# Moving one VectorE copy from odd to even units, and lifting two GpSimd waits, in a cross-attention stage

## The chip, the core and the metric

The kernel runs on one core of a Trainium2 chip. A core has TensorE (PE; PEld is its weight load), VectorE (DVE), ScalarE (ACT), GpSimd (POOL) and the queue that issues DMAs (SP). Each engine works through its own list of instructions in order; engines meet at semaphores, which one instruction raises and another waits for. The metric is device microseconds of one execution, as the median of three runs.

## The reference, cut to what matters

The whole program is a two-layer decoder over 4 sequences of 256 tokens of width 256: six sublayers (A to F here), each followed by a residual add and a layer norm. The change lies in the fifth, E, a cross-attention with latent keys and a rotary part:

```
kv_c = kv @ W_kvc                       # 64 wide
q_c = q @ W_dq                          # 96 wide
q_nope = (q_c @ W_uq)  per head;  q_rope = rope(q_c @ W_qr) per head
k_nope = (kv_c @ W_uk) per head;  k_rope = rope(kv_c @ W_kr)
scores = (q_nope . k_nope + q_rope . k_rope) * scale
good = (k_ids <= seg) & (k_ids >= seg - 8)
attn = softmax(where(good, scores, -1e30))
out = concat_heads(attn @ v) @ W_o      # 16 heads
x = layernorm(x + out)
```

## The kernel before

Stages A to F run one after the other; each engine has its own function for each stage, with its order written out by hand. In stage E the weights of keys and values are folded beforehand, so that for each head a 128-row query (64 rows rotary, 64 rows in the latent space) meets a 128-row key, and the values are the 64-row latents.

The 16 heads go in 8 pairs `p`. A pair has 8 units `u`: batch `u // 2`, head `u % 2` of the pair. The count over all is `n = 8 * p + u`. Each engine has a function `body(p, par, first, look)` for one pair; `e_loop` calls it for the first pair, for six pairs in a loop of two, and for the last pair (`look` false: there is no next pair to prepare). What each does in unit `u`, in this order:

- PE: the scores of unit `u + 2` (L1130, `score`; 4 matmuls); while `u < 6`, chunk `u` of the next pair's query projection (L1118, `chunk`; 2 matmuls); in even units `values(n - 1)` (L1147), the product of the weights of units `n - 2` and `n - 1` with the latents; then `turn(n)` (L1138), the transposes of unit `n`, which wait for DVE's `e_nd` (normalised).
- DVE: `unit_max(n + 1)` (L1237, L1240: adds the mask, takes the row maximum from PSUM); `norm(n)` (L1246 reciprocal, L1250 two multiplications in SBUF), which raises `e_nd`; in some units `out_evac` (L1261), the copy of a finished `values` from PSUM to `cT`, which waits for `e_pv`; in units 0, 1, 3, 4 `rope` (L1231), the product of a chunk with cosines or sines for the next pair.
- ACT: the exponentials of unit `n + 1` (L1205); in units 2 and 5 the two copies of an absorbed chunk (L1198, L1199); the copy of the transposes of unit `n` to SBUF (`PT`, L1220), for which `values` waits.
- POOL: for each half `n` of the next pair's tokens two adds (L1310 into `QA`, L1315 into `QB`) of the cosine and the sine product, and then the copies of the weights of the pair after that (L1301, L1302).

Each engine's instructions run strictly in the order of this list, so a wait in the middle of DVE's unit holds up its next `unit_max` and `norm`. The functions that the change touches:

Of the kernel before, what the change touches and what calls it, by code (L numbers as in the profile page):

```python
# [57 lines left out]
def decoder(nc, t):  # L58

    with ExitStack() as ctx:  # L60
# [154 lines left out]
        S = {}  # L215
# [50 lines left out]
        def tail_dve(dve, st, residual, nb=4):  # L266
            s = tails[st]

            def stats(i):
                dve.wait_ge(s["out"], i + 1)  # L270
                residual(i, bank[i % nb], resid[:, i % 4, :]).then_inc(s["res"], 1)
                dve.wait_ge(s["res"], i + 1)
                dve.bn_stats(bnst[:, i, :], resid[:, i % 4, :]).then_inc(s["mv"], 1)
                dve.wait_ge(s["mv"], 2 * i + 1)
                dve.bn_aggr(mv[:, i, :], bnst[:, i, :]).then_inc(s["mv"], 1)  # L275

            def norm(i):
                dve.wait_ge(s["rs"], i + 1)
                dve.tensor_scalar(xtok[:, i, :], resid[:, i % 4, :], mv[:, i, 0:1], rstd[:, i:i + 1],
                                  ALU.subtract, ALU.mult).then_inc(s["xn"], 1)  # L280

            for i in range(NT):
                if i >= 2:
                    norm(i - 2)
                stats(i)
            norm(NT - 2)
            norm(NT - 1)
# [89 lines left out]
        def bcast(tab, reps):  # L377
            return tab[:, :].unsqueeze(1).broadcast_to([P, reps, SEQ])
# [711 lines left out]
        def e_loop(eng, body):  # L1090
            body(0, 0, True, True)
            with eng.Fori(0, PAIRS // 2 - 1) as r:
                body(2 * r + 1, 1, False, True)
                body(2 * r + 2, 0, False, True)
            body(PAIRS - 1, 1, False, False)
# [129 lines left out]
        def stage_e_dve(dve):  # L1225
            def rope(p, par, c, wait):
                n, w = c // 3, c % 3
                dve.wait_ge(S["e_pj"], 6 * p + c + 1)
                if wait is not None:
                    dve.wait_ge(S["e_sum"], wait)  # L1230
                dve.tensor_tensor(ropeT[n][w][:, :].rearrange("p (r n) -> p r n", r=2),  # L1231
                                  bank[c % 2][:, :].rearrange("p (r n) -> p r n", r=2),
                                  bcast((cos_t, sin_t)[w], 2), ALU.mult).then_inc(S["e_dv"], 1)

            def unit_max(n, u):
                dve.wait_ge(S["e_s"], n + 1)
                dve.memset(spare[:, u % 4:u % 4 + 1], 0.0)  # L1237
                for s in range(2):
                    c = slice(s * SEQ, (s + 1) * SEQ)
                    ins = dve.tensor_tensor_reduce(E4[u % 4][:, c], bank[2 + u % 2][:, c], band[:, 2 * (u // 2) + s, :],  # L1240
                                                   1.0, 3.0e38, ALU.add, ALU.min, nmax[:, u % 4, s:s + 1])
                ins.then_inc(S["e_mx"], 1)

            def norm(n, u):
                dve.wait_ge(S["e_ex"], n + 1)
                dve.reciprocal(rec[:, u % 4, :], sums[:, u % 4, :]).then_inc(S["e_n"], 1)  # L1246
                dve.wait_ge(S["e_n"], n + 1)
                for s in range(2):
                    c = slice(s * SEQ, (s + 1) * SEQ)
                    ins = dve.tensor_scalar(E4[u % 4][:, c], E4[u % 4][:, c], rec[:, u % 4, s:s + 1], None, ALU.mult)  # L1250
                ins.then_inc(S["e_nd"], 1)

            for c in (0, 1, 3, 4):
                rope(0, 0, c, None)
            dve.wait_ge(S["k_pool"], 3 * NT + 2)
            unit_max(0, 0)

            def out_evac(m, b):

                dve.wait_ge(S["e_pv"], m + 1)  # L1260
                dve.tensor_copy(cT[:, ds(m * SEQ, SEQ)], bank[6 + b % 2][:, 0:SEQ]).then_inc(S["e_z"], 1)  # L1261

            def body(p, par, first, look):
                for u in range(8):
                    n = 8 * p + u
                    if look or u < 7:
                        unit_max(n + 1, (u + 1) % 8)
                    norm(n, u)
                    if u % 2 == 1 and not (first and u == 1):
                        out_evac(4 * p + u // 2 - 1, (u // 2 + 3) % 4)  # L1270
                    if look and u in (0, 1, 3, 4):
                        rope(p + 1, 1 - par, u, 2 * p + u // 3 + 1)

            e_loop(dve, body)
            out_evac(4 * PAIRS - 1, 3)

            def residual(i, bk, r):
                return dve.tensor_tensor(r, bk[:, 0:D], xtok[:, i, :], ALU.add)

            tail_dve(dve, "E", residual)  # L1280
# [16 lines left out]
        def stage_e_pool(pool):  # L1297
            def weights(p, par):
                if not isinstance(p, int) or p >= 2:
                    pool.wait_ge(S["e_pj"], 6 * (p - 1))  # L1300
                pool.tensor_copy(wE[par][:, 0:2, :], wqr[:, :, ds(p, 1), :].rearrange("p w a n -> p w (a n)"))  # L1301
                pool.tensor_copy(wE[par][:, 2, :], aW[:, ds(p, 1), :].rearrange("p a n -> p (a n)")).then_inc(S["e_w"], 1)  # L1302
                pool.wait_ge(S["e_w"], p + 1)

            def add(p, par, n):
                c = slice(n * 512, (n + 1) * 512)
                pool.wait_ge(S["e_dv"], 4 * p + 2 * n + 2)
                if not (isinstance(p, int) and p == 0):
                    pool.wait_ge(S["e_nd"], 8 * p - 5 + 3 * n)
                pool.tensor_tensor(QA[par][0:KVC, c], ropeT[n][0][0:KVC, :], ropeT[n][1][0:KVC, :],  # L1310
                                   ALU.add).then_inc(S["e_half"], 1)
                pool.wait_ge(S["e_half"], 2 * p + n + 1)
                if not (isinstance(p, int) and p == 0):
                    pool.wait_ge(S["e_nd"], 8 * p - 4 + 3 * n)
                pool.tensor_tensor(QB[par][KVC:P, c], ropeT[n][0][KVC:P, :], ropeT[n][1][KVC:P, :],  # L1315
                                   ALU.add).then_inc(S["e_sum"], 1)
                pool.wait_ge(S["e_sum"], 2 * p + n + 1)

            pool.wait_ge(S["f_as"], 2)
            weights(0, 0)  # L1320
            weights(1, 1)
            add(0, 0, 0)
            add(0, 0, 1)
            with pool.Fori(0, PAIRS // 2 - 1) as r:
                for x in range(2):
                    add(2 * r + 1 + x, 1 - x, 0)
                    add(2 * r + 1 + x, 1 - x, 1)
                    weights(2 * r + 2 + x, x)
            add(PAIRS - 1, 1, 0)
            add(PAIRS - 1, 1, 1)  # L1330
# [396 lines left out]
```

## Time and profile before

| what | value |
|---|---|
| median of 3 runs | 946.4 us (944.93 to 946.84) |
| profiled execution | 946.4 us |
| its span in the profile | 944.5 us |
| PE busy over the span | 886.1 us (94%) |
| DVE busy | 563.3 us (60%) |
| ACT busy | 419.1 us (44%) |
| POOL busy | 114.0 us (12%) |
| chain that ended last | PE 89%, DVE 5%, ACT 3%, issue 2%, DMA 1% |

The span is the time between the first and the last instruction that the profile records; the execution has 1.9 us around it. A busy share is an average over all stages. The chain that ended last is followed back from the last instruction: what stands on it took its time from the total, what does not was hidden. Times in the timeline are microseconds from the span's start.

### The profile page before, as it was taken

To read this page: it belongs to the slowest core of one execution; us is meant where nothing else is said; L and a number is where in the kernel's file an instruction comes from. 1 tells how busy PE (TensorE), PEld (TensorE's weight loads), DVE (VectorE), ACT (ScalarE), POOL (GpSimd) and SP (SyncE) were. 2 spreads that over 40 slices of the span, in tenths; PEclk is the share of its full clock that TensorE was granted. 3 is DMA by queue.
4 is the path that set the end of the run, shared out by engine and by line. 5 is a ranking of instruction groups with operands and counts; after the bars stand their busy time and mean duration, and the time that the engine had idled before them with its cause. 6 is when DMAs were issued, how large, how long until landed. Compare 5 with 4: busy or idle time off the path is not lost.

```text
span 944.5 us, 14823 instructions
## 1 busy us (share of the span) xinstructions
PE 886.1 (94%) x5024; PEld 593.3 (63%) x5024; DVE 563.3 (60%) x1836; ACT 419.1 (44%) x1050; POOL 114.0 (12%) x177
## 2 busy tenths in 40 slices
PE   6899999787799999999999999999999999999996
PEld 4555554364358587777777767885666666784553
DVE  4578787477845455454545444214777777546765
ACT  2467676316430344444444443003776777413221
POOL 1000000021102820000000000113222322020101
PEclk9999999798799999999999999999999999999998
DMA  9500000010200001010010000002000000000000
GB/s 325 211 2 1 1 1 2 5 52 0 90 1 1 18 18 34 17 33 17 17 33 17 22 12 1 0 1 112 1 1 0 0 0 0 2 1 0 11 12 22
DMA packets 8493, 25.83 MB, mean 27 GB/s; under 512 B 1824, under 2 KB 4256, under 8 KB 7456
## 3 DMA queue, kind: packets, MB, share of 16 engines
q1 hardware_dynamic: 8448, 25.23, 7.7%
q8 instruction: 28, 0.46, 0.2%
q14 instruction: 17, 0.14, 0.0%
HBM read 24.18 MB, written 1.05 MB: 27 GB/s over the span
## 4 chain that ended last, share of the span: by engine, by line
PE 89%; DVE 5%; ACT 3%; issue 2%; DMA 1%; POOL 0%; SPq 0%; POOLq 0%; DVEq 0%; ACTq 0%
PE bank L917 12%; PE bank L1357 7%; PE bank L490 7%; PE bank L923 6%; PE bank L963 6%; PE bank L1130 5%; PE bank L1118 4%; PE bank L520 4%; PE bank L1147 3%; PE bank L464 3%; PE bank L1138 3%; PE bank L1154 3%; PE bank L865 3%; PE bank L955 3%; PE bank L941 3%; PE bank L855 2%
## 5 line engine op out<-in xcount | busy, mean ns | idle before, releaser
L917 PE MATMUL bank<-xT,wD 128*128 128x512 f32 x256 | 120.1, 593 | 1.1 <-ACT att L1006 1.1
L293 POOL TENSOR_SCALAR vareps<-mv 128x1 f32<-128x1 f32 x48 | 13.4, 279 | 701.6 <-DVE mv L275 612.8
L1013 ACT ACTIVATE E<-E,nmax 128x128 f32<-128x128 f32 (+1 forms) x128 | 57.1, 447 | 77.3 <-DVE nmax L1049 77.3
L628 ACT ACTIVATE att<-bank 128x1024 f32<-128x1024 f32 x64 | 65.5, 1023 | 56.1 <-PE bank L490 56.1
L1066 DVE COPY big<-bank 128x256 f32 (+1 forms) x64 | 27.1, 424 | 103.5 <-PE bank L956 103.4
L642 DVE TENSOR_REDUCE rope_t<-bank 128x4 f32<-128x1024 f32 x64 | 78.0, 1221 | 13.7 <-PE bank L482 13.7
L1357 PE MATMUL bank<-big,xT 128*128 128x512 f32 x160 | 72.6, 596 | 0.0
L302 ACT COPY xT<-bank 128x256 f32<-128x256 f32 x32 | 11.9, 372 | 126.9 <-PE bank L248 126.9
L917 PEld LDWEIGHTS bank<-xT,wD 128*128 128x128 f32 x256 | 46.2, 190 | 34.4 <-issue 31.6
L1130 PE MATMUL bank<-keys,att 128*128 128x256 f32 x256 | 65.8, 380 | 0.2 <-DVE nmax L1240 0.2
L1029 ACT COPY PT<-bank 128x384 f32<-128x384 f32 x64 | 30.5, 477 | 78.4 <-PE bank L947 78.4
L923 PEld LDWEIGHTS bank<-wD,xT 128*128 128x128 f32 x512 | 62.0, 192 | 2.0 <-issue 0.5
L923 PE MATMUL bank<-wD,xT 128*128 128x128 f32 x512 | 62.2, 275 | 0.0
L490 PE MATMUL bank<-E,PT 32*128 32x256 f32 x352 | 52.6, 414 | 8.1 <-ACT att L628 3.6
L490 PEld LDWEIGHTS bank<-E,PT 32*128 32x128 f32 x352 | 34.1, 192 | 36.2 <-issue 25.6
L963 PE MATMUL bank<-woD,big 128*128 128x256 f32 x256 | 56.6, 379 | 0.0
L1220 ACT COPY PT<-bank 128x512 f32<-128x512 f32 x64 | 37.1, 582 | 38.0 <-PE bank L1138 37.6
L963 PEld LDWEIGHTS bank<-woD,big 128*128 128x128 f32 x256 | 48.0, 190 | 6.2
L1118 PE MATMUL bank<-att,wE 96*128 96x512 f32 x96 | 48.9, 595 | 1.1 <-ACT att L1193 0.7
L482 PE MATMUL bank<-PT,E 32*128 32x256 f32 x352 | 48.5, 404 | 1.4 <-DVE rope_t L642 1.4
L1357 PEld LDWEIGHTS bank<-big,xT 128*128 128x128 f32 x160 | 28.6, 190 | 29.6 <-issue 29.0
L1130 PEld LDWEIGHTS bank<-keys,att 128*128 128x128 f32 x256 | 43.8, 191 | 4.4 <-issue 1.1
(219 smaller groups left out, 1838.2 us busy)
## 6 DMA issues: line engine op xcount, KB each, us to landing
wD<-in_wD SPq DMA_DIRECT2D x16, 384.0 KB, 3.1
big<-in_wF SPq DMA_DIRECT2D x1, 2560.0 KB, 8.6
big<-in_woE SPq DMA_DIRECT2D x1, 2048.0 KB, 17.9
woD<-in_woD SPq DMA_DIRECT2D x1, 2048.0 KB, 8.2
xT<-in_xT SPq DMA_DIRECT2D x1, 1024.0 KB, 5.0
keys<-in_wqk SPq DMA_DIRECT2D x1, 1024.0 KB, 7.0
woD<-in_ctxtok SPq DMA_DIRECT2D x2, 512.0 KB, 9.0
big<-in_ctxT SPq DMA_DIRECT2D x1, 1024.0 KB, 9.3
```

What stands on the lines that cost most here:

```text
L482: return pe.matmul(bank[2 * (n % 2) + jj][:, (1 - w) * SEQ:(2 - w) * SEQ], QM[r % 3][rows, w, qt * P:(qt + 1) * P], KM[r % 3][rows, w, :], ...
L490: return pe.matmul(bank[4 + jj][:, w * SEQ:(w + 1) * SEQ], KM[r % 3][rows, w, kt * P:(kt + 1) * P], QM[r % 3][rows, w, :], start=True, sto ...
L520: ins = pe.matmul(bank[7][32 * j:32 * j + 32, :], VO[:, 2 * b + kt, GRP * g + j, :], et(r, kt)[:, j * 512:(j + 1) * 512], start=(kt == 0), ...
L628: act.activation(et(r, kt)[:, pair * 1024:(pair + 1) * 1024], bank2[2][:, :], ACT.Exp).then_inc(S["a_ex"], 1)
L642: dve.tensor_reduce(mpad[r % 2][qt].rearrange("p (i d) -> p i d", d=HD0)[:, 4 * pair:4 * pair + 4, 0], bank2[n % 2][:, :].rearrange("p (i ...
L917: ins = pe.matmul(bk[:, :], wD[par][:, c % 2, k, :], xT[:, k, (c // 2) * 512:(c // 2) * 512 + 512], start=(k == 0), stop=(k == KD - 1))
L923: ins = pe.matmul(bk[:, i * P:(i + 1) * P], xT[:, k, tt * P:(tt + 1) * P], wD[par][:, 2, k, :], start=(k == 0), stop=(k == KD - 1))
L963: ins = pe.matmul(out, zT[:, h * TOK + i * P:h * TOK + (i + 1) * P], woD[:, h, :], start=(h == 0), stop=(h == HEADS - 1))
L1013: ins = act.activation(E2[b % 2][:, c], E2[b % 2][:, c], ACT.Exp, scale=-1.0, bias=nmax[:, b, s:s + 1], accum_out=sums[:, b, s:s + 1])
L1118: pe.matmul(bank[c % 2][:, :], wE[par][:, which, :], qc[:, n * 512:(n + 1) * 512], start=True, stop=True).then_inc(S["e_pj"], 1)
L1130: ins = pe.matmul(bank[2 + x][:, s * SEQ:(s + 1) * SEQ], q[par][:, tt * P:(tt + 1) * P], key[:, b * SEQ:(b + 1) * SEQ], start=True, stop=True)
L1357: ins = pe.matmul(bank[m % 4][:, :], xT[:, k, i * P:(i + 1) * P], wF[:, k, c * 512:(c + 1) * 512], start=(k == 0), stop=(k == KD - 1))
```

## The change

Two edits in stage E. On DVE, `out_evac` stands in even units instead of odd ones: in each even unit `u` (but not in the first unit of the first pair) the copy that stood in unit `u + 1` comes right after `norm` of unit `u`. What is copied, and how often, is the same. On POOL, the two waits for `e_nd` ahead of the adds go; the adds then wait only for their two rope products (`e_dv`), and the second for the first.

```diff
@@ stage_e_dve, body
                     norm(n, u)
-                    if u % 2 == 1 and not (first and u == 1):
+                    if u % 2 == 0 and not (first and u == 0):
                         out_evac(4 * p + u // 2 - 1, (u // 2 + 3) % 4)
                     if look and u in (0, 1, 3, 4):
                         rope(p + 1, 1 - par, u, 2 * p + u // 3 + 1)
@@ stage_e_pool, add
                 pool.wait_ge(S["e_dv"], 4 * p + 2 * n + 2)
-                if not (isinstance(p, int) and p == 0):
-                    pool.wait_ge(S["e_nd"], 8 * p - 5 + 3 * n)
+
                 pool.tensor_tensor(QA[par][0:KVC, c], ropeT[n][0][0:KVC, :], ropeT[n][1][0:KVC, :],
                                    ALU.add).then_inc(S["e_half"], 1)
                 pool.wait_ge(S["e_half"], 2 * p + n + 1)
-                if not (isinstance(p, int) and p == 0):
-                    pool.wait_ge(S["e_nd"], 8 * p - 4 + 3 * n)
                 pool.tensor_tensor(QB[par][KVC:P, c], ropeT[n][0][KVC:P, :], ropeT[n][1][KVC:P, :],
                                    ALU.add).then_inc(S["e_sum"], 1)
```

## Rows read from the trace of the kernel before

**Rows 1.** Chain of work that ended last, 640 to 830: shares by line.
```profile
by line: PE bank L1130 25.6%; PE bank L1118 21.7%; PE bank L1147 17.4%; PE bank L1138 15.7%; PE bank L1154 7.8%; ACT att L1199 2.4%; ACT att L1198 2.1%; ACT PT L1220 1.8%; PE bank L1100 1.0%; issue 1.0%; PE bank L963 0.7%; PE bank L248 0.5%
```

**Rows 2.** One pair: length, then busy time and instructions of each engine, PEclk.
```profile
699.20:719.95 20.75, 20.32 (x110) 13.11 (x108) 15.91 (x73) 14.90 (x44) 5.70 (x6) 1.00 0.00 1
```

**Rows 3.** Waits of stage E: who, for whom; us in total, times, longest.
```profile
PE bank L1147 <- ACT PT L1220: 3.0, 7, 0.4
```

**Rows 4.** Timeline of that pair on PE: start, us, engine, line, operation.
```profile
699.20 0.66 PE L1138 MATMUL bank<-ident,E 128*128 128x128 f32 x4
...
701.42 0.60 PE L1138 MATMUL bank<-ident,E 128*128 128x128 f32 x4
...
703.68 1.08 PE L1147 MATMUL bank<-PT,kvtok 128*64 128x256 f32 x8
...
704.69 0.66 PE L1138 MATMUL bank<-ident,csg 128*128 128x128 f32 x4
...
710.19 0.66 PE L1138 MATMUL bank<-ident,E 128*128 128x128 f32 x4
...
714.31 1.08 PE L1147 MATMUL bank<-PT,kvtok 128*64 128x256 f32 x8 [0.43 <-ACT PT L1220]
...
715.33 0.66 PE L1138 MATMUL bank<-ident,csg 128*128 128x128 f32 x4
...
716.68 0.60 PE L1138 MATMUL bank<-ident,csg 128*128 128x128 f32 x4
...
719.95 0.66 PE L1138 MATMUL bank<-ident,E 128*128 128x128 f32 x4
```

**Rows 5.** Timeline of the same pair on DVE.
```profile
698.40 0.69 DVE L1231 TENSOR_TENSOR rope_t<-bank,cos_t 128x512 f32<-128x512 f32 x1 [0.71 <-PE bank L1118]
...
699.01 0.42 DVE L1240 CUSTOM_DVE_ANT_0 csg<-bank,band 128x256 f32<-128x256 f32 x1
...
699.90 0.62 DVE L1250 TENSOR_SCALAR E<-E,rec 128x256 f32<-128x256 f32 x2
...
702.24 0.42 DVE L1240 CUSTOM_DVE_ANT_0 csg<-bank,band 128x256 f32<-128x256 f32 x1
...
703.12 0.62 DVE L1250 TENSOR_SCALAR csg<-csg,rec 128x256 f32<-128x256 f32 x2
...
704.55 0.95 DVE L1250 TENSOR_SCALAR csg<-csg,rec 128x256 f32<-128x256 f32 x2
...
711.31 0.42 DVE L1261 COPY big<-bank 128x256 f32 x1
...
711.75 0.42 DVE L1240 CUSTOM_DVE_ANT_0 csg<-bank,band 128x256 f32<-128x256 f32 x1
...
712.69 0.61 DVE L1250 TENSOR_SCALAR csg<-csg,rec 128x256 f32<-128x256 f32 x2
```

**Rows 6.** Timeline of the last pair's end, PE and DVE.
```profile
815.10 1.08 PE L1147 MATMUL bank<-PT,kvtok 128*64 128x256 f32 x8
...
816.12 1.09 PE L1138 MATMUL bank<-ident,csg 128*128 128x128 f32 x8
816.23 0.42 DVE L1261 COPY big<-bank 128x256 f32<-128x256 f32 x1 [1.90 <-PE bank L1147]
...
817.05 3.62 PE L1154 MATMUL bank<-uW,big 128*128 128x256 f32 x16
```

**Rows 7.** Timeline of the same pair on ACT and POOL.
```profile
703.04 0.51 ACT L1205 ACTIVATE csg<-csg,nmax 128x256 f32<-128x256 f32 x1 [0.40 <-DVE nmax L1240]
...
703.82 1.27 POOL L1310 TENSOR_TENSOR att<-rope_t 64x512 f32<-64x512 f32 x1 [9.04 <-DVE csg L1250]
...
704.16 0.58 ACT L1198 COPY att<-bank 64x512 f32<-64x512 f32 x1
...
712.61 0.58 ACT L1198 COPY att<-bank 64x512 f32<-64x512 f32 x1 [0.15 <-PE bank L1118]
...
713.68 0.58 ACT L1220 COPY PT<-bank 128x512 f32<-128x512 f32 x1
```

## Prediction

> **What bounds the kernel now.** I read the chain of waits first, cut to stage E, because both edits lie there. Its list by line [rows 1] is TensorE's four loops (scores, projection chunks, values, transposes) with some 6% from ScalarE's copies; no VectorE and no GpSimd line stands in it. One pair of heads from the windows [rows 2] says the same: 20.75 us, of which PE is busy 20.32, DVE 15.91, POOL 5.70, at a granted clock of 1.00. The missing 0.43 us is one wait per pair: `values` of unit 6 for ScalarE's copy of the transposes of unit 5; the view of waits has it 7 times, 3.0 us in total [rows 3]. So PE sets the time, and VectorE is hidden only because it runs ahead. How far ahead, the timeline tells: PE starts the transposes of unit 2 at 704.69 [rows 4], and DVE's `norm`, which they need, has ended at 703.12 + 0.62 = 703.74 [rows 5], 0.95 earlier. This lead is what the first edit touches.
>
> **Edit 1, the copy moved to even units.** The copy of unit `u` waits for `values(n - 1)`, which PE issues in its own even unit, right ahead of `turn(n)`. In unit 2 these values run from 703.68 to 704.76 [rows 4], a whole us after `norm` of unit 2 has ended. In an odd unit the copy found them long done; in an even unit DVE stops there until PE has caught up, and the lead is gone. Behind the waiting copy on DVE stand `rope` (units 0 and 4), `unit_max(n + 2)` and `norm(n + 1)`, and PE's `turn(n + 1)` waits for that `norm`.
>
> I price this for one pair from the start of the even unit's transposes, `turn(n)` = 0. Steps on DVE: the copy starts at 0.11 (816.23 against 816.12 [rows 6], the one kind of place where the old kernel's copy did wait; the same row starts 0.05 after the values end, and I take 0.05 for a signal); the next operation 0.44 after the copy's start (711.31 to 711.75 [rows 5]); after a `rope` `unit_max` starts 0.61 later (698.40 to 699.01); from the start of `unit_max` to the two multiplications 0.94 (711.75 to 712.69), or 0.89 (699.01 to 699.90); these take 0.62. On the other side stands what PE does from `turn(n)` to `turn(n + 1)` now [rows 4]: with a chunk between 2.22 (699.20 to 701.42), without 1.35 (715.33 to 716.68).
> - Unit 0 (a rope follows): 0.11 + 0.44 + 0.61 + 0.89 + 0.62 + 0.05 = 2.72 against 2.22: PE stands 0.5 us. Six pairs, as the first pair has no copy there: 3.0.
> - Unit 2 (no rope): 0.11 + 0.44 + 0.94 + 0.62 + 0.05 = 2.16 against 2.22: nothing. The chunk covers it with 0.06 to spare.
> - Unit 4 (a rope): again `turn(5)` 0.5 late. But what comes late next is ScalarE: `unit_max(6)` now starts at 0.11 + 0.44 + 0.61 = 1.16, its exponential 0.80 later (702.24 [rows 5] to 703.04 [rows 7]), the absorbed copies 1.12 after that (703.04 to 704.16), the copy of the transposes 1.07 later (712.61 to 713.68), and the values of unit 6 another 0.63 later (714.31 [rows 4]): 4.78, where they stand at 714.31 - 710.19 = 4.12 now. The loss is 0.66, in which the 0.5 of `turn(5)` is contained; seven pairs: 4.6.
> - Unit 6 (no rope, but no chunk in unit 7 either): 2.16 against 1.35: 0.81; seven pairs: 5.7.
> - Last pair: no chunks at all, so units 0, 2 and 4 have unit 6's sequence, 3 x 0.81. In unit 6 both transposes run together today and the output projection follows 0.93 after their start (816.12 to 817.05 [rows 6]); `norm(7)` now stands behind the copy, with no maximum, and I take 0.9. Together 3.3.
>
> Sum: 3.0 + 4.6 + 5.7 + 3.3 = 16.6 us. Nothing is gained against it: the copies are as many as before, and the output projection, which needs `cT`, does not wait for a copy that would come earlier.
>
> What of this the old trace does not show is a mid-loop wait of `out_evac`. From below it is 0 (the values are done, or the lead grows back inside the unit), from above the sums just made; I take the sums, because the rows of unit 2 put the values' end 1.02 us behind `norm`.
>
> **Edit 2, POOL's waits gone.** The first add of a half now starts as soon as the second rope product is there. For tokens 0 to 511 it starts today behind `norm(2)` (703.82 [rows 7]) and lies on top of `norm(3)`, whose two multiplications then take 0.95 instead of 0.62 [rows 5] and end 0.41 after the add does (705.09 to 705.50). It moves on to `norm(2)`. By the steps above, rope 1 ends at 2.67 + 0.69 = 3.36 after `turn(0)`, the add runs from about 3.44 to 4.71, `norm(2)` ends at 5.12, and `turn(2)` is due at 5.49 + 0.5 = 5.99: hidden, with 0.87 to spare, so 0. For the other half rope 4 ends at 0.55 + 0.69 = 1.24 after `turn(4)`; the add from 1.32 to 2.59 meets the multiplications of `norm(5)`, which would start at 2.05; they end at 3.00 instead of 2.67. That is 0.33 more on `turn(5)`, but ScalarE's chain to 4.78 covers it: from `turn(5)` at 3.05 PE is at the values 1.39 later (701.42 to 703.68 less the chunk of 0.87, the difference of 2.22 and 1.35 [rows 4]), at 4.44. So 0 again. The two weight copies that POOL issues behind the adds come earlier too and can meet `norm(6)`; `turn(6)` needs that only 1.02 after the values' start (714.31 to 715.33 [rows 4]), at 5.80, so these also cost 0. A gain from the second edit has no place either: the slowed `norm(3)` is not on the chain, and no score waits for an add. From above it costs what rival B says.
>
> **Result.** The profiled execution took 946.4, which is also the median: 946.4 + 16.6 = 963.0. Its own range is 960 to 968: signals of 0.15 (the wait on PE at 712.61 [rows 7]) in place of 0.05 add some 0.1 at three places of each pair, 2 us in all, and unit 2 could then start to cost as well.
>
> **Rivals.**
> - **B, the second add gets between the two halves of `norm`, 974 us.** The old adds wait for a `norm` each, so the trace has no two adds in a row against one `norm`. Now the second add follows the first at once. If it takes its turn after the first multiplication, `norm(5)` ends one add later: 2.80 + 1.27 + 0.35 = 4.42, PE reaches the values at 4.42 + 0.05 + 1.39 = 5.86, 1.74 instead of 0.66 behind today: 7.6 more over seven pairs. Likewise `norm(2)` would end at 6.54 against 5.99, 0.6 for six pairs: 3.6. 963.0 + 11.2 = 974.2. For it speaks that the slowed `norm(3)` did wait for the add's end; against it that the second multiplication there followed the first without a gap.
>   The Trainium skill ("SBUF — State Buffer", section "Who interferes with whom") says that VectorE in a two-port mode and GpSimd shut each other out for a whole instruction, whoever issues first. By this rule each order is possible at each meeting, and the outcome is B's 974 if the add is the earlier one. The slowed `norm(3)`, 0.95 against 0.62, agrees with the rule for the order that it shows.
> - **C, DVE recovers its lead where a rope stood, 955 us.** Today DVE idles 0.71 us ahead of rope 0 [rows 5] because its chunk is late; if waits of units 0 and 4 only swallow such idle time, units 6 and the last pair are left: 5.7 + 3.3 = 9.0. Against it: the idle time lies before the copy's new place, not behind it.
> - **D, not slower, 943 to 946 us.** The one mechanism is that `values(n - 1)` are done before `norm(n)` ends, in all units; then the copy waits for nothing, an earlier add lets `norm(3)` run its 0.62, and at best PE's waits for ScalarE go as well, 3.0 us [rows 3]: 943.4. It decides where the values' end comes before 703.74 in unit 2; it is at 704.76. PE would have to run a us earlier against DVE than it does.
>
> **How the numbers follow.** Forecast 0.63, B 0.20, C 0.10, D 0.07. The range goes from C's 955 to a little over B's 974, so 955 to 976; D and the outer edges of B and C are left out. A measurement of this kernel can tell some 0.2%, 1.9 us, from no change: D splits into 0.03 faster and 0.04 the same; all others are slower, 0.93.
>
> **What would show it.** In the changed trace `out_evac` (L1261) must wait for `values` in nearly every even unit, not twice; PE's transposes (L1138) must wait for DVE's L1250 mostly in units 1, 5 and 7 by 0.5 to 0.9, little in unit 3; the pair should last about 22.7 us (20.75 + 0.5 + 0.66 + 0.81); VectorE lines must appear in the chain of stage E. Adds (L1310, L1315) should stand back to back, and the multiplications under them at some 0.95; a `norm(5)` of 2 us or more would be B. I am wrong if the pair stays below 21.2 us, or if PE's new idle time has another releaser than L1250 and, in unit 6, the copy to `PT`.

## The result, and the profile after

The changed kernel takes 971.5 us (median of four runs, 966.2 to 972.3) against 946.6 us for the kernel before in its four runs: a ratio of 1.0254, 95% interval 1.0216 to 1.0292. It is slower by 24.9 us. The forecast was 963.0; the time lies inside its range of 955 to 976, outside the likeliest case's own 960 to 968, and next to rival B's 974.

The profiled execution took 971.8 us (span 968.8), 25.4 more than that of before. The chain that ended last, by engine, from the page of the changed kernel, answers to the page's row of before (PE 89%, DVE 5%):

```profile
PE 81%; DVE 11%; issue 4%; ACT 1%; DMA 1%; POOL 0%; SPq 0%; DVEq 0%; POOLq 0%; ACTq 0%
```

VectorE is on the chain now. The waits of stage E (who waits for whom; us in total, times, longest) say where:

```profile
DVE big L1261 <- PE bank L1147: 45.5, 31, 5.2
PEld bank L1138 <- DVE E L1250: 28.4, 17, 2.6
...
PEld bank L1138 <- DVE csg L1250: 15.5, 23, 1.0
PE bank L1138 <- DVE E L1250: 15.4, 15, 1.8
...
PE bank L1138 <- DVE csg L1250: 5.6, 10, 0.7
```

The copy (L1261) waits for the values 31 times out of 32. PE's transposes (L1138) wait for VectorE's multiplications (L1250) 25 times, 15.4 + 5.6 = 21.0 us; the PEld rows are waits of the same kind seen from the weight load, and are not added. The wait of [rows 3], the values for ScalarE, is no longer among those of PE.

The timeline of PE over one pair, from the transposes of unit 4 to those of the next unit 4; it answers to [rows 4]:

```profile
716.74 0.66 PE L1138 MATMUL bank<-ident,E 128*128 128x128 f32 x4
...
720.88 0.66 PE L1138 MATMUL bank<-ident,E 128*128 128x128 f32 x4 [1.75 <-DVE E L1250]
...
723.34 0.66 PE L1138 MATMUL bank<-ident,csg 128*128 128x128 f32 x4
...
725.47 0.66 PE L1138 MATMUL bank<-ident,csg 128*128 128x128 f32 x4 [0.61 <-DVE csg L1250]
...
729.10 0.66 PE L1138 MATMUL bank<-ident,E 128*128 128x128 f32 x4
...
731.85 0.66 PE L1138 MATMUL bank<-ident,E 128*128 128x128 f32 x4 [0.36 <-DVE E L1250]
...
735.29 0.66 PE L1138 MATMUL bank<-ident,csg 128*128 128x128 f32 x4
...
737.51 0.60 PE L1138 MATMUL bank<-ident,csg 128*128 128x128 f32 x4
...
740.79 0.66 PE L1138 MATMUL bank<-ident,E 128*128 128x128 f32 x4
```

The differences of these starts are the lengths of the units, and they are the ruler of everything below. This pair lasts 24.05 us instead of 20.75 (23.74 where no loop branch lies at its end). Unit 5's transposes wait 1.75 us for VectorE, unit 7's 0.61, unit 1's 0.36. The biggest of these waits, on VectorE and GpSimd:

```profile
716.96 0.42 DVE L1261 COPY big<-bank 128x256 f32 x1 [1.09 <-PE bank L1147]
717.31 0.68 DVE L1231 TENSOR_TENSOR rope_t<-bank,sin_t 128x512 f32<-128x512 f32 x1
...
718.07 1.26 POOL L1309 TENSOR_TENSOR att<-rope_t 64x512 f32<-64x512 f32 x1 [7.02 <-DVE rope_t L1231]
...
718.80 2.02 DVE L1250 TENSOR_SCALAR E<-E,rec 128x256 f32<-128x256 f32 x2
...
719.41 1.26 POOL L1312 TENSOR_TENSOR att<-rope_t 64x512 f32<-64x512 f32 x1
```

The two multiplications of `norm(5)` start at 718.80 under the first add (718.07 to 719.33) and end at 720.82, 0.15 after the second add (719.41 to 720.67). They take 2.02 us in place of 0.62 [rows 5]. Each taken by itself:

```profile
718.80 0.69 DVE L1250 TENSOR_SCALAR E<-E,rec 128x256 f32<-128x256 f32 x1
...
719.40 1.42 DVE L1250 TENSOR_SCALAR E<-E,rec 128x256 f32<-128x256 f32 x1
719.41 1.26 POOL L1312 TENSOR_TENSOR att<-rope_t 64x512 f32<-64x512 f32 x1
```

The first one ends 0.15 after the first add. The second one and the second add start within 0.01 us of each other, and it is the multiplication that takes 1.42 instead of some 0.35, while the add keeps its 1.26. All 14 meetings of this kind in this profile (`norm(2)` and `norm(5)` of seven pairs) look the same.

### The profile page after: what moved, and what is told of

It reads as the page before. It is cut to its first block, busy times and chain, and to the rows that moved or that the text cites. A ratio compares the mean times of both kernels' runs of the same rounds, so it can differ in the third digit from the quotient of the medians.

```text
span 968.8 us, 14796 instructions
## 1 busy us (share of the span) xinstructions
PE 892.6 (92%) x5024; PEld 593.0 (61%) x5024; DVE 579.1 (60%) x1836; ACT 423.9 (44%) x1050; POOL 113.9 (12%) x177
## 4 chain that ended last, share of the span: by engine, by line
PE 81%; DVE 11%; issue 4%; ACT 1%; DMA 1%; POOL 0%; SPq 0%; DVEq 0%; POOLq 0%; ACTq 0%
PE bank L917 11%; PE bank L1354 7%; PE bank L490 7%; PE bank L923 6%; PE bank L963 6%; PE bank L520 3%; PE bank L464 3%; PE bank L1130 3%; PE bank L1154 3%; PE bank L865 3%; PE bank L1147 3%; PE bank L955 3%; PE bank L941 3%; PE bank L1118 3%; PE bank L1138 2%
```

## The experiments

All times stand against the kernel before on the same chip, run beside them: 945.0 us for the first four, 945.5 for the last four. For each kernel the table gives the lengths of the units as PE shows them: the time in us from the start of one unit's transposes to the next, in the fourth pair (which ends ahead of no loop branch). They are differences of rounded starts, good to 0.01.

| kernel | 0-1 | 1-2 | 2-3 | 3-4 | 4-5 | 5-6 | 6-7 | 7-0 |
|---|---|---|---|---|---|---|---|---|
| before | 2.22 | 3.28 | 2.22 | 3.27 | 2.22 | 2.92 | 1.36 | 3.27 |
| changed | 2.75 | 3.44 | 2.22 | 3.28 | 4.13 | 2.47 | 2.13 | 3.32 |
| copy alone | 2.75 | 3.32 | 2.22 | 3.27 | 2.73 | 3.09 | 2.13 | 3.33 |
| waits alone | 2.22 | 3.79 | 2.22 | 3.27 | 2.67 | 2.48 | 1.35 | 3.28 |
| second wait back | 2.75 | 3.32 | 2.22 | 3.28 | 3.05 | 2.76 | 2.14 | 3.32 |
| copy behind the rope | 2.22 | 3.27 | 2.22 | 3.27 | 2.22 | 3.01 | 2.12 | 3.33 |
| small operation between | 2.75 | 3.32 | 2.22 | 3.27 | 3.09 | 2.73 | 2.13 | 3.32 |
| unit 6 only | 2.22 | 3.27 | 2.22 | 3.27 | 2.22 | 2.92 | 2.13 | 3.33 |
| absorbed copies late | 2.22 | 3.28 | 2.21 | 3.28 | 2.22 | 2.41 | 1.36 | 3.27 |

My theory from the profile had two costs: (1) the copy's wait, which puts whatever stands behind it on VectorE after the values; (2) two adds in a row, which keep `norm(5)` from its operands. The rivals were that one of them does nothing without the other, or that the order does not matter.

**The copy alone.** Against the kernel before, one line:

```diff
-                    if u % 2 == 1 and not (first and u == 1):
+                    if u % 2 == 0 and not (first and u == 0):
```

> The copy in even units as in the changed kernel, GpSimd's two waits kept. Theory 1 (two costs: the copy's wait on VectorE in units 0, 4, 6 and in the last pair, and two adds in a row against norm(5)): only the first cost is left, 3.2 + 4.6 + 5.4 + 3.0 = 16 us, so 962 to 964; unit 4 to unit 6 lasts 5.8 us in place of 6.60, and no norm is over 1 us. Rival (the copy's order is all of it, the adds are hidden): 970 to 972, unit 4 to unit 6 still 6.6.

Measured: 962.2 us, ratio 1.0184 (1.0141 to 1.0226), 17.2 us more. Units 4 to 6 last 2.73 + 3.09 = 5.82. So the copy's place alone makes 17 of the 25 us, and GpSimd's waits, when kept, hold `norm(5)` free.

**The waits alone.** Against the kernel before:

```diff
-                if not (isinstance(p, int) and p == 0):
-                    pool.wait_ge(S["e_nd"], 8 * p - 5 + 3 * n)
...
-                if not (isinstance(p, int) and p == 0):
-                    pool.wait_ge(S["e_nd"], 8 * p - 4 + 3 * n)
```

> The copy stays in odd units, GpSimd's two waits are gone. Theory 1: the second add gets between the two multiplications here too; norm(2) and norm(5) last some 2 us. VectorE's lead hides most of it: turn(2) comes 0.5 late in seven pairs, turn(5) 0.4 late but inside PE's wait for ScalarE in unit 6: 3.5 us, 950. Rival (the waits do nothing without the other edit): 946.6, norm(2) and norm(5) at most 1 us.

Measured: 948.9 us, ratio 1.0043 (1.0026 to 1.0061), 3.9 us more. The timeline of its `norm(5)`, with both adds:

```profile
709.40 1.27 POOL L1308 TENSOR_TENSOR att<-rope_t 64x512 f32<-64x512 f32 x1 [5.57 <-DVE rope_t L1231]
...
710.13 2.02 DVE L1250 TENSOR_SCALAR E<-E,rec 128x256 f32<-128x256 f32 x2
...
710.74 1.26 POOL L1311 TENSOR_TENSOR att<-rope_t 64x512 f32<-64x512 f32 x1
...
712.21 0.66 PE L1138 MATMUL bank<-ident,E 128*128 128x128 f32 x4 [0.29 <-DVE E L1250]
```

The multiplications take the same 2.02 us with the copy in its old place. Unit 4-5 is 0.45 longer, and 5-6 is 0.44 shorter, since PE would have waited there for ScalarE anyway; what stays is the 0.51 of unit 1-2 in seven pairs, 3.6 us. The rival that the waits do nothing by themselves falls, and so does my sum's 0 for this edit: the waits that were removed had kept the two adds apart, with a `norm` between.

**The second wait back.** Against the changed kernel:

```diff
                 pool.wait_ge(S["e_half"], 2 * p + n + 1)
+                if not (isinstance(p, int) and p == 0):
+                    pool.wait_ge(S["e_nd"], 8 * p - 4 + 3 * n)
```

> The changed kernel with GpSimd's wait ahead of the second add put back; the first add stays early. Theory 1: norm(5) meets one add and lasts about 1 us instead of 2.02, unit 4 to unit 6 lasts 5.8 in place of 6.6, unit 1 to unit 2 3.27 in place of 3.45, and PE stands at most 1 us at a time, so the granted clock stays 1.00 in stage E: 963 to 965. Rival (any early add costs the same, or the copy's order is all): 970 to 972.

Measured: 961.4 us, ratio 1.0180 (1.0131 to 1.0230). `norm(5)` in its timeline:

```profile
712.98 1.26 POOL L1309 TENSOR_TENSOR att<-rope_t 64x512 f32<-64x512 f32 x1 [3.39 <-DVE rope_t L1231]
...
713.71 0.94 DVE L1250 TENSOR_SCALAR E<-E,rec 128x256 f32<-128x256 f32 x2
...
714.71 0.66 PE L1138 MATMUL bank<-ident,E 128*128 128x128 f32 x4 [0.67 <-DVE E L1250]
```

0.94 instead of 2.02, and the time is that of the copy alone. The early first add is free, as the forecast had it: its 0.33 on unit 4-5 (3.05 against 2.73) comes back in 5-6 (2.76 against 3.09), where ScalarE's chain is the bound. The expected 963 to 965 was 2 us too high. Beside the moved copy, the whole price of edit 2 is the second add.

**A small operation between the adds.** Against the changed kernel, a one-column zeroing on GpSimd (a tile `gap` and a semaphore of its own are declared further up):

```diff
                                    ALU.add).then_inc(S["e_half"], 1)
+                pool.memset(gap[:, 0:1], 0.0).then_inc(S["e_gap"], 1)
                 pool.wait_ge(S["e_half"], 2 * p + n + 1)
+                pool.wait_ge(S["e_gap"], 2 * p + n + 1)
```

> The changed kernel with a small GpSimd operation (zeroing one column) between the two adds, and the second add waiting for both, so that it starts some 0.15 us later. Theory 1a (what decides is which engine asks first: the second multiplication of norm(5) came just after the second add and lost): with the later add the second multiplication goes first, norm(5) lasts 1.0 to 1.2 us, and the time is that with the second wait back, 961 to 964. Rival 1b (the second add, once GpSimd has the memory, keeps norm out whatever the gap): norm(5) stays above 2 us, 971 to 973.

Measured: 961.7 us, ratio 1.0182 (1.0157 to 1.0208). Lines are numbered one or more higher here:

```profile
713.09 1.26 POOL L1310 TENSOR_TENSOR att<-rope_t 64x512 f32<-64x512 f32 x1 [6.66 <-DVE rope_t L1232]
...
713.82 0.97 DVE L1251 TENSOR_SCALAR E<-E,rec 128x256 f32<-128x256 f32 x2
...
714.30 0.09 POOL L1312 MEMSET gap<- 128x1 f32 x1
714.53 1.39 POOL L1315 TENSOR_TENSOR att<-rope_t 64x512 f32<-64x512 f32 x1
```

One more instruction and one more wait make the kernel 10 us faster than the changed one. The second add starts 0.18 after the first has ended (714.35 to 714.53) instead of 0.08; now the multiplications get through in 0.97 us and the add is the one that is held: 1.39 us in place of 1.26. The second multiplication by itself, against that add:

```profile
714.46 0.33 DVE L1251 TENSOR_SCALAR E<-E,rec 128x256 f32<-128x256 f32 x1
714.53 1.39 POOL L1315 TENSOR_TENSOR att<-rope_t 64x512 f32<-64x512 f32 x1
```

It starts 0.07 ahead of the add and is not held. So it is not that GpSimd keeps VectorE out while it has work; a shift of 0.1 us in the second add's start turns round which of the two is held.

**The copy behind the rope.** Against the kernel before:

```diff
-                    if u % 2 == 1 and not (first and u == 1):
-                        out_evac(4 * p + u // 2 - 1, (u // 2 + 3) % 4)
                     if look and u in (0, 1, 3, 4):
                         rope(p + 1, 1 - par, u, 2 * p + u // 3 + 1)
+                    if u % 2 == 0 and not (first and u == 0):
+                        out_evac(4 * p + u // 2 - 1, (u // 2 + 3) % 4)
```

> The copy in even units, but behind the rope of units 0 and 4 instead of ahead of it; GpSimd's waits kept. Theory 1 (the price of a unit is what stands on VectorE between the copy and the next norm, less what PE has to do): units 0 and 4 now cost nothing (2.16 against 2.22 us), unit 6 and the last pair stay, 5.4 + 3.0: 954 to 956. Rival (any copy in an even unit costs its wait for the values, wherever it stands): as with the copy alone, 962 to 964.

Measured: 953.8 us, ratio 1.0104 (1.0057 to 1.0151). Units 0-1 and 4-5 are back at 2.22. VectorE and PE in unit 0:

```profile
717.02 0.69 DVE L1231 TENSOR_TENSOR rope_t<-bank,cos_t 128x512 f32<-128x512 f32 x1 [1.38 <-PE bank L1118]
717.82 0.66 PE L1138 MATMUL bank<-ident,E 128*128 128x128 f32 x4
718.06 0.42 DVE L1261 COPY big<-bank 128x256 f32 x1 [0.35 <-PE bank L1147]
719.30 0.61 DVE L1250 TENSOR_SCALAR E<-E,rec 128x256 f32<-128x256 f32 x2
720.04 0.60 PE L1138 MATMUL bank<-ident,E 128*128 128x128 f32 x4
```

All 32 copies still wait for the values, 37.2 us in total, but the rope's time no longer lies between it and the next `norm`, which ends at 719.91, in time for 720.04. A late copy costs what stands behind it, as far as PE has no work to cover it, and not its wait.

**Unit 6 only.** Against the kernel before:

```diff
-                    if u % 2 == 1 and not (first and u == 1):
+                    if (u in (6,) or u - 1 in (0, 2, 4)) and not (first and u < 2):
```

> The kernel before, with the copy of unit 6 alone moved into the even unit; GpSimd's waits kept. Theory 1: turn(7) comes 0.77 late in seven pairs and the last pair loses 0.9 at its end: 6.3 us and some 0.3 at the loop's two branches, 951 to 953; units 0 to 5 as before (2.22, 3.27, 2.22, 3.27, 2.22, 2.9). Rival (one late copy per pair lets VectorE make good what it lost): 945 to 947.

Measured: 952.8 us, ratio 1.0085 (1.0062 to 1.0109), 7.3 us more. Of the eight units only 6-7 (2.13) and a little of 7-0 differ. The loss is not made good later in the pair.

**The changed kernel again.**

> The changed kernel once more, beside the others on the same chip. Theory: one waiting of PE of 1.75 us in seven was followed by about 4 us at a granted clock of 0.53 to 0.64, which cost 1.6 us; it comes in some executions and not in others, so this profile has 0 to 3 such places, and without one the time is 966 to 970. Rival (the place belongs to pair 1): the same pair shows it again, 971 to 972.

Measured: 971.5 us, ratio 1.0265 (1.0231 to 1.0299). The reason for this run was a place in the first profile, right behind a wait of 1.75 us in the second pair. The windows of that place (length; busy time and instructions of PE, PEld, DVE, ACT and POOL; granted clock) in the first profile:

```profile
693.70:695.50 1.80, 0.06 (x1) 0.00 (x1) 1.80 (x4) 1.76 (x6) 1.52 (x2) 1.00 0.00 0
695.50:697.50 2.00, 2.00 (x7) 1.82 (x8) 1.33 (x7) 1.05 (x4) 0.63 (x2) 0.53 0.00 0
697.50:699.60 2.10, 2.10 (x11) 0.72 (x10) 0.00 (x0) 0.67 (x4) 0.00 (x0) 0.64 0.00 0
```

The granted clock is 0.53 and 0.64 there, so mostly at the lower of the two levels, 1.2 GHz; unit 5-6 of this pair lasts 4.10 us instead of 2.47, 1.6 us lost. In the second profile of the same kernel the stretch that holds this pair is at the full level:

```profile
690.00:710.00 20.00, 17.28 (x89) 10.47 (x87) 15.14 (x63) 12.58 (x37) 4.71 (x6) 1.00 0.01 2
```

The other 13 waits of unit 5 in the two profiles, 1.64 to 1.82 us, kept the clock. So the place does not belong to pair 1. But my expectation of 966 to 970 without it did not come true either: the second profile has the same span, 968.8, as its first transposes of stage E start at 657.87 against 656.32. Among the profiles of all the kernels here this start lies anywhere from 652.55 to 657.87, without regard to the change; what moves it stays open.

**The absorbed copies late.** A version that might beat the kernel before, and that tests the one wait of PE in a pair [rows 3]:

```diff
-                    if look and u in (2, 5):
-                        absorbed(p + 1, 1 - par, u // 3)
+                    if look and u == 2:
+                        absorbed(p + 1, 1 - par, 0)
                     act.wait_ge(S["e_tr"], n + 1)
                     act.copy(PT[u % 2][:, :], bank[4 + u % 2][:, :]).then_inc(S["e_pt"], 1)
+                    if look and u == 7:
+                        absorbed(p + 1, 1 - par, 1)
```

> The kernel before, with ScalarE's second pair of absorbed copies moved from unit 5 to the end of unit 7, so that PE's values of unit 6 no longer wait behind them. If the 0.43 us per pair is all that PE loses inside a pair: 7 x 0.43 = 3.0 us less, 942 to 944 (0.3 percent). Rival (the wait reappears at the next thing that ScalarE does late, the exponentials of the next pair): 945 to 947.

Measured: 942.3 us, ratio 0.9964 (0.9948 to 0.9980), 3.3 us less. Unit 5-6 goes from 2.92 to 2.41 in all seven pairs, 3.6 us, and no other unit of these pairs grows. In the last pair, which has no chunk to cover it, unit 0-1 lasts 2.03 instead of 1.36, as VectorE waits there for the exponentials behind the late copies: there the rival is right for 0.67 us. This is the fastest kernel of the study.

## Why the prediction was right or wrong

The terms of the sum, against what the turns of PE show. Those of the changed kernel are taken from its second profile, in which the granted clock stayed at 1.00 in stage E:

| term | forecast, us | measured, us |
|---|---|---|
| unit 0, copy ahead of a rope | 3.0 | 3.1 (6 x 0.52) |
| unit 1, `norm(2)` under the adds | 0 | 1.4 (6 x 0.17, 0.4 in the first pair) |
| unit 2 | 0 | 0 |
| units 4 and 5, copy and adds | 4.6 | 10.2 (7 x 1.46); with the copy alone 4.6 |
| unit 6 | 5.7 | 5.3 (6 x 0.77 + 0.66) |
| unit 7 to the next pair | none | 1.0 |
| last pair | 3.3 | 3.0 |
| sum | 16.6 | 24.0 |

The second profile's span is 24.3 us longer than that of before (968.8 against 944.5): 24.0 by the table, and 0.3 because its stage E starts that much later (657.87 against 657.57). With the 1.6 us of the lower clock the sum for the first profile is 25.6; its stage E starts 1.25 earlier (656.32), so its span too is 24.3 longer. The 25.4 of the execution times hold another 1.1 that lie outside the span.

The time lies in the forecast's range because the range took in B's 974, and not because the likeliest case came out.

- **Edit 1 held in the units that I priced.** The lead is gone, the copy waits 31 times of 32 (not in unit 2 of the first pair, where the adds hold `norm(2)`), a unit costs what stands behind the copy less what PE has to do, ScalarE's chain takes over from `turn(5)` in unit 5, and unit 2 is just covered. That the copy alone measured 17.2 against 16.6 is in part luck: unit 6 and the last pair cost less than forecast (5.3 and 3.0 for 5.7 and 3.3; a unit of the last pair 0.66 and not 0.81), and 1.0 between pairs and 0.3 in unit 1 were not in the sum.
- **The step that failed is edit 2, put at 0.** In the likeliest case I let only the first add meet `norm(5)`. The second one did as well: `turn(5)` came 4.14 us after `turn(4)`, where I had 3.05, and ScalarE's chain to 4.78 could no longer hide it. The pair lasts 23.74 us and not 22.7; with the copy alone it lasts 22.84. This was rival B, at 0.20, with its own sign, a `norm(5)` of 2 us or more (2.02), and its mechanism is the one that the runs show: with the second add held back (961.4) or 0.1 us later (961.7) the loss of edit 2 is gone. The waits alone cost 3.9 us, so the 0 was wrong without the moved copy too.
- **B's size was too large**, 11.2 us for the adds. Stage E, from its first transposes to its last product, lasts 210.2 us in the second profile of the changed kernel and 203.5 with the copy alone: 6.7. In the first profile it is 8.3 with the lower clock's 1.6, and the medians differ by 9.3 (971.5 less 962.2), in which the stages ahead differ too. I had the first multiplication end before the second add starts, and 0.35 for the second multiplication after it; in the trace the second add starts 0.08 after the first has ended, and the multiplications end only 0.15 after it (720.67 to 720.82). For `norm(2)` I had 0.6 a pair, where 0.17 were measured.
- **What I read wrongly in the rows.** [rows 5] and [rows 7] showed one add that holds one `norm`, 0.95 instead of 0.62, and I took the second multiplication's prompt start there as a sign against B. It had no competitor: the second add waited for that very `norm`. The Trainium skill, in "SBUF — State Buffer", section "Who interferes with whom", has the order of issue decide who blocks, and not the operation. The traces here agree with it where the starts lie clearly apart: the first add, 0.73 ahead, holds the first multiplication (0.69 us), and a multiplication 0.07 ahead holds the add (1.39 us). In the changed kernel the second multiplication and the second add start within 0.01 us of each other, the multiplication by a hair the earlier in the record, and it was held all the same; at that distance the record can't tell who came first. So 0.1 us was in question, which no row of before could tell, and 0.63 against 0.20 was too sure.
- **Not in the sum at all**: 1.0 us between unit 7 and the next pair, most of it at two of the seven places. There PE's loop branches back; with `turn(7)` late, 7-0 lasts 3.63 instead of 3.27 at these two, and 3.33 at the others. The profile names no releaser (it has "issue" for 0.27 us). That the branch was hidden while PE's sequencer ran ahead is an argument, not shown.
- **C and D** fell with the first profile: unit 0 and units 4-5 do cost, and the copy waits 31 times.

## What to carry to other kernels

In a hand-written order an operation that waits for another engine's newest result makes the two engines take turns, and its price is everything that stands between it and the next thing the other engine needs, less the work that the other engine has meanwhile; put it one step later, or behind the work that does not depend on it. A wait that looks idle may keep apart two operations that get in each other's way: before it is taken out, look at what lies beside the moved work on the engine that it can hold up. And look for the small wait that is left in the bound engine's timeline: 0.43 us a pair, moved off by one reordering on another engine, was the only gain found here.

## What was not expected of the hardware

Two multiplications of 0.62 us together took 2.02 us beside two GpSimd adds of which the second began 0.08 us after the first had ended, and 0.97 us when it began 0.18 us after that end. Where the second multiplication and the second add began within 0.01 us of each other, the multiplication was the one held, 28 times of 28 in the two profiles of the changed kernel. The kernel with the additional GpSimd instruction was 9.8 us faster than the one without it (971.5 less 961.7). A wait of PE of 1.75 us was followed by a stretch at a granted clock of 0.53 to 0.64 once, and 13 like it (1.64 to 1.82 us) were not, in two profiles of one kernel.
